# First-batch transposes into four PSUM banks, key-stack ones from POOL, one time factor of the state-space loop on VectorE

## The chip, the cores and the metric

The kernel runs on one NeuronCore of a Trainium2 chip. The metric is the device time of one execution in microseconds (us), lower is better. PE is TensorE (matmuls and transposes), DVE is VectorE, ACT is ScalarE, POOL is GpSimd, and SP is the engine that here only issues DMAs. The engines run their own instruction streams and meet only at semaphores.

## What is computed

A state-space convolution kernel makes 192 rows of 512 for each of 8 batches, 128 text rows are put behind them, and one transformer layer runs on the 320 rows of each batch. Cut to what matters:

```python
def reference(x, txt, ...):                       # x (8,192,64,2), txt (8,128,512)
    dtA = A * exp(log_dt)[:, None]                # A (192,64) complex
    C = x * (exp(dtA) - 1) / A                    # per batch, (8,192,64)
    K = 2 * real(einsum('chn,hnl->chl', C, exp(dtA[:, :, None] * arange(512))))
    h = concatenate([K, txt], axis=1)             # (8, 320, 512)
    n = layernorm(h)
    q, k, v = heads(n @ Wq.T, 32), heads(n @ Wk.T, 8), heads(n @ Wv.T, 8)   # head size 16
    h = h + softmax(q @ k.T / 4) @ v @ Wo.T + bo
    n = layernorm(h)
    gate, up = silu(qlinear(n, w_gate)), qlinear(n, w_up)   # ternary weights, 8-bit rows
    return h + qlinear(gate * up, w_down)
```

## The kernel before

The program has three parts, one after the other, each with hand-written instruction streams for every engine. Nothing schedules them: each engine takes its instructions in the order of the source, and a `wait_ge` holds everything behind it on that engine.

**The state-space part** (`ssm_phase`). The exponentials are split in two factors, so that K becomes a sum over 128 rows (64 states, real and imaginary) of a state factor times a time factor. A loop of NK = 6 rounds, written out on every engine, makes 16 heads a round in two halves, u = 0 and u = 1, of 8 heads for each of hh = 0 and 1. For each half DVE makes four state factors `fac[0]` and `fac[1]` (line 301, 128x512, one input in PSUM and one in SBUF), POOL makes four time factors `fac[2]` and `fac[3]` (line 198, both inputs in SBUF), and PE multiplies them in 64 pairs (line 432) into one PSUM bank, which ACT copies out (line 376). There is one buffer for each half: POOL and DVE may write half u of round k only when PE has done half u of round k-1, which they learn from the semaphore `s_k` (lines 194 and 297). PE waits for four increments of `s_fl` from DVE and four of `s_fu` from POOL ahead of each half (lines 426 to 428). From the third round on DVE adds one `bn_stats` of a text tile behind the factors of each half (line 313).

**The attention part** (`attention_phase`) begins with a prologue for the first batch. DVE takes moments of the first batch's rows, POOL makes their 1/standard deviation (`rstd`, line 1323, groups 0, 1 and 2: the first batch's rows, the text of the others, the state-space rows of the others), DVE normalises three row tiles into `xb` (line 1469), and PE turns them (`transpose_first`, line 895) in four chunks of 128 columns. All four chunks go through the same PSUM bank `PJ`: ACT copies a chunk to `xT` with three copies (`copy_x`, lines 1121 to 1127) and PE waits for that before the next chunk. Then PE projects keys (`project(0, 0, c)`, line 913, four chunks c of two matmuls each), then queries in four groups n = 1 to 4. Each projection is split in three bf16 terms: ACT rounds `PJ` (`part1`, line 1133), DVE takes the rest (`rest1`, line 1368), ACT rounds that (`part2`, line 1137), and POOL takes the last rest (`part3`, line 1299). SP stores the parts to DRAM and loads them again in another layout as the key stack `ks` and query stacks `qs`.

`ks` has 96 rows of parts and two rows of ones (rows `KR` to `KR + 1`), which meet the two rows of row maxima that are put in `qs` later. DVE writes those ones once into each of two buffers (lines 1486 and 1488); the text after that is written in the order

```python
aggregate(rest)
nc.vector.memset(ks[0][KR:KR + 2, :, :], 1.0)
offsets(2)
nc.vector.memset(ks[1][KR:KR + 2, :, :], 1.0)
for p in range(2):
    for unit in range(10):
        maximum(0, p, unit)
```

`aggregate(rest)` sets off POOL's `rstd(2)`, `offsets(2)` (line 1450) waits for it, and ACT's `normalise_rows` waits for the offsets. `maximum` (line 1375) is the row maximum of the score rows that PE makes with `rows` (line 834) in two PSUM buffers `R`; PE may be two rows ahead of DVE. The query projections n = 3 and 4 of the first batch stand between the `rows` of p = 0 and p = 1. ACT normalises and stores the rows of the other batches between those projections, and waits for the last of these stores before its first exponential (line 1162). From there a loop over the batches runs with everything of the next batches folded in.

**The feed-forward part** works on 20 tiles of 128 rows and begins when the last batch is done.

## Time and profile before

| | |
|---|---|
| median of 3 timed runs | 1020.68 us (1020.54 to 1022.09) |
| the profiled execution's own time | 1014.24 us |
| its span, first to last instruction | 1012.3 us |
| around the span | 1.9 us |
| granted TensorE clock, mean of the span | 0.934 of full speed |
| PE busy | 890.1 us (88%) |
| DVE busy | 719.9 us (71%) |
| ACT busy | 599.0 us (59%) |
| POOL busy | 205.8 us (20%) |
| chain that ended last | PE 69%, DVE 9%, ACT 4%, issue 3%, POOL 1% |
| state-space loop | 63.2 to 121.7 us of the span |
| first batch's prologue | 131.6 to 189.8 us of the span |

The profiled execution is 6.4 us shorter than the median of the timed runs. Times of day below are microseconds from the start of its span. A row of the timeline gives the start, the length and the engine of an instruction or of some like it in a row (x3), and in brackets how long the engine had been idle and which engine's work ended that. Busy shares are averages; what an edit is worth is read from the stage that it touches.

### The profile page before, as it was taken

To read this page: it belongs to the slowest core of one execution; us is meant where nothing else is said; L and a number is where in the kernel's file an instruction comes from. 1 tells how busy PE (TensorE), PEld (TensorE's weight loads), DVE (VectorE), ACT (ScalarE), POOL (GpSimd) and SP (SyncE) were. 2 spreads that over 40 slices of the span, in tenths; PEclk is the share of its full clock that TensorE was granted. 3 is DMA by queue.
4 is the path that set the end of the run, shared out by engine and by line. 5 is a ranking of instruction groups with operands and counts; after the bars stand their busy time and mean duration, and the time that the engine had idled before them with its cause. 6 is when DMAs were issued, how large, how long until landed. Compare 5 with 4: busy or idle time off the path is not lost.

```text
span 1012.3 us, 19918 instructions
## 1 busy us (share of the span) xinstructions
PE 890.1 (88%) x6758; PEld 453.7 (45%) x6778; DVE 719.9 (71%) x1560; ACT 599.0 (59%) x887; POOL 205.8 (20%) x272
## 2 busy tenths in 40 slices
PE   2238956899999998999999999998978999999996
PEld 2238833453454443444544544442224445555442
DVE  5876557667677775777776776767555888888872
ACT  5935345455665654656655556554633777777774
POOL 0039611001111110110110111100133343333320
PEclk9559977698999999999999999997789999999997
DMA  5094047335365664755663634436551222222211
GB/s 192 3 370 167 1 135 226 119 99 145 109 183 161 163 184 132 160 172 156 166 189 88 182 120 124 144 109 167 130 161 40 71 62 62 62 72 83 62 43 42
DMA packets 104648, 127.91 MB, mean 126 GB/s; under 512 B 36160, under 2 KB 69760, under 8 KB 104064
## 3 DMA queue, kind: packets, MB, share of 16 engines
q1 hardware_dynamic: 102208, 122.39, 41.8%
q10 hardware_dynamic: 2368, 4.59, 1.4%
q8 instruction: 41, 0.67, 0.3%
q14 instruction: 31, 0.25, 0.1%
HBM read 81.79 MB, written 38.54 MB: 119 GB/s over the span
## 4 chain that ended last, share of the span: by engine, by line
PE 69%; DVE 9%; ACT 4%; issue 3%; POOL 1%; DMA 1%; DVEq 0%; SPq 0%; ACTq 0%; POOLq 0%
PE attention_ST L1050 13%; PE attention_PJ L913 10%; PE attention_R L834 8%; PE attention_ST L854 8%; PE attention_OA L870 7%; PE attention_PJ L941 7%; PE attention_PJ L1066 7%; PE attention_OA L872 3%; DVE attention_mx L1375 3%; PE attention_PJ L921 2%; PE attention_PJ L885 1%; DVE room L1390 1%; PE attention_OA L1058 1%; PE attention_R L1058 1%; DVE attention_ho L1398 1%
## 5 line engine op out<-in xcount | busy, mean ns | idle before, releaser
L1375 DVE TENSOR_REDUCE attention_mx<-attention_R 128x1 f32<-128x320 f32 x640 | 282.1, 482 | 143.5 <-PE attention_R L834 140.3
L834 PE MATMUL attention_R<-attention_ks,attention_qs 96*128 96x320 bf16 x640 | 157.0, 313 | 21.6 <-DVE attention_mx L1375 12.8
L1162 ACT ACTIVATE attention_pr<-attention_ST 128x640 f32<-128x640 f32 x160 | 112.2, 703 | 96.7 <-PE attention_ST L854 94.7
L1162 ACT ACTIVATE room<-attention_ST 128x640 f32<-128x640 f32 x160 | 112.6, 705 | 89.0 <-PE attention_ST L854 82.2
L854 PE MATMUL attention_ST<-attention_qs,attention_ks 98*128 98x320 bf16 (+1 forms) x768 | 146.9, 313 | 1.3 <-ACT attention_pr L1162 0.8
L834 PEld LDWEIGHTS attention_R<-attention_ks,attention_qs 96*128 96x128 bf16 x640 | 56.2, 99 | 150.5 <-DVE attention_mx L1375 83.4
L1299 POOL TENSOR_TENSOR attention_qp<-attention_rr,attention_qp 128x320 bf16<-128x320 f32 x40 | 31.6, 791 | 356.0 <-ACT attention_qp L1137 356.0
L913 PE MATMUL attention_PJ<-attention_xw,wqT 128*128 128x320 f32 x256 | 93.8, 466 | 4.9 <-DVE attention_rr L1368 3.4
L1050 PE MATMUL attention_ST<-gT,room 128*128 128x512 bf16 x320 | 83.7, 385 | 3.5 <-DVE room L1534 3.5
L1537 DVE SCALAR_TENSOR_TENSOR attention_pr<-attention_ST,attention_sc,room 128x512 f32<-128x512 f32 x80 | 59.9, 749 | 32.7 <-ACT room L1286 31.3
L1050 PE MATMUL attention_ST<-uT,room 128*128 128x512 bf16 x320 | 83.0, 382 | 0.0
L1390 DVE RECIPROCAL room<-room 128x80 f32<-128x80 f32 x128 | 80.7, 639 | 0.0
L854 PEld LDWEIGHTS attention_ST<-attention_qs,attention_ks 98*128 98x128 bf16 (+1 forms) x768 | 58.6, 103 | 43.6 <-issue 17.0
L941 PE MATMUL attention_PJ<-woT,attention_aT 128*128 128x512 f32 x128 | 67.3, 631 | 3.5 <-DVE attention_ho L1403 2.3
L1286 ACT ACTIVATE room<-attention_ST,attention_sc 128x512 f32<-128x512 f32 x80 | 53.9, 674 | 22.7 <-PE attention_ST L1050 22.7
L1266 ACT ACTIVATE attention_pr<-attention_pr,cst,attention_sc 128x1024 f32<-128x1024 f32 x40 | 49.3, 1234 | 20.3 <-DVE attention_sc L1554 20.3
L1306 POOL TENSOR_TENSOR attention_aT<-attention_aT,room 128x256 f32<-128x256 f32 x32 | 23.5, 734 | 186.0 <-DVE room L1390 164.4
L913 PEld LDWEIGHTS attention_PJ<-attention_xw,wqT 128*128 128x128 f32 x256 | 43.3, 196 | 30.8 <-issue 15.9
L432 PE MATMUL ssm_pk<-ssm_facU,ssm_facL 128*64 128x64 f32 x384 | 29.5, 231 | 22.9 <-DVE ssm_e L301 18.9
L1050 PEld LDWEIGHTS attention_ST<-uT,room 128*128 128x128 bf16 x320 | 31.5, 99 | 38.4 <-issue 1.3
L1344 POOL TENSOR_TENSOR room<-room 128x512 f32<-128x512 f32 x20 | 25.4, 1268 | 114.4 <-DMA room<-h_scratch 114.4
L870 PE MATMUL attention_OA<-attention_pr,attention_vt 128*32 128x320 f32 x512 | 45.3, 464 | 1.3 <-issue 0.7
(217 smaller groups left out, 1485.8 us busy)
## 6 DMA issues: line engine op xcount, KB each, us to landing
attention_qs<-parts_scratch SPq DMA_DIRECT2D x192, 80.0 KB, 2.8
outs_scratch<-room SPq DMA_DIRECT2D x32, 320.0 KB, 2.7
room<-h_scratch SPq DMA_DIRECT2D x40, 256.0 KB, 3.0
parts_scratch<-attention_qp SPq DMA_DIRECT2D x40, 240.0 KB, 2.7
room<-outs_scratch SPq DMA_DIRECT2D x32, 160.0 KB
attention_aT<-outs_scratch SPq DMA_DIRECT2D x32, 160.0 KB
out_dram<-room SPq DMA_DIRECT2D x20, 256.0 KB, 3.0
room<-in_L_ffn_w_gate_dram SPq DMA_DIRECT2D x4, 1024.0 KB, 9.1
```

The source lines that it names most:

```text
L834: mm(R[:, k, 0:SEQ], qsf[p][0:KR, 128 * t:128 * t + 128], ks[par][0:KR, 2 * p + t // 10, :], start=True, stop=True).then_inc(c_m.sem, 1)
L854: ins = mm(o, ks[par][:, g, c0:c0 + cn], qs[p][:, GRP * gp + 2 * u + h, :], start=True, stop=True)
L870: mm(OA[32 * j:32 * j + 32, 0:SEQ], vt[par][:, ch, g, :], pr[p % 2][:, 2 * gp + ch, j, :], start=(ch == 0), stop=False)
L913: ins = mm(PJ[:, 0:SEQ], w, xT[:, c, 0:SEQ], start=(c == 0), stop=(c == 3))
L941: ins = mm(PJ[:], tokens, P["woT"][:, c, :], start=(c == 0), stop=(c == 3))
L1050: ins = mm(ps[n % 2], xqT[par][:, c, :], P[w][:, n, c::4, :], start=(c == 0), stop=(c == 3))
L1066: ins = mm(PD[:], hqT[par][:, 8 * h + k, :], dT[h][:, k, :], start=(h == 0 and k == 0), stop=(h == 1 and k == 7))
L1162: nc.scalar.activation(pr[p % 2][:, unit // 2, 2 * (unit % 2):2 * (unit % 2) + 2, :], ST[n % 2][:, :, 0:SEQ], ACT.Exp).then_inc(c_e.sem, 1)
L1286: A(sg[n % 2], PG[n % 2], ACT.Silu, scale=sc[par][:, SXG:SXG + 1]).then_inc(c_si.sem, 1)
L1375: nc.vector.reduce_max(mx[p % 2][:, t:t + 1], R[:, t % 2, 0:SEQ], axis=AX.X).then_inc(c_mr.sem, 1)
L1390: ins = nc.vector.reciprocal(part, part)
L1537: stn(hid[par][:, 512 * n:512 * n + 512], PU[n % 2], s(SXU), sg[n % 2], ALU.mult, ALU.mult).then_inc(c_mu.sem, 1)
```

## The change

There are three edits.

- **Transposes.** The four chunks of `transpose_first` go to four PSUM banks, `PF = [PJ, R[0], R[1], ST[0][0]]`, none of which is in use then. PE waits once for the rows, turns all four chunks, and waits chunk by chunk for ACT's copies in the key projection instead.
- **Ones.** POOL writes the two `ks` rows of ones, right behind `rstd(1)` and ahead of its first `part3`; DVE's two memsets go.
- **Time factor.** Of the eight time factors of a round of the state-space loop the last one (u = 1, hh = 1, v = 1) moves from POOL to DVE, behind DVE's state factors of that half, and it counts on DVE's semaphore. DVE's two `bn_stats` of a round both move to u = 0.

```diff
+        PF = [PJ[:], R[:, 0, :], R[:, 1, :], ST[0][:, 0, :]]
@@ transpose_first, project
                     if c == 0:
                         wait(pe, c_x, c_x.this(0))
-                    else:
-                        wait(pe, c_xT, c_xT.this(0, c))
                     for part, (t0, tn) in enumerate(((0, 96), (96, 96), (NH, 128))):
-                        ins = nc.tensor.transpose(PJ[:, t0:t0 + tn], xb[...], P["ident"][0:tn, 0:tn])
+                        ins = nc.tensor.transpose(PF[c][:, t0:t0 + tn], xb[...], P["ident"][0:tn, 0:tn])
...
-                    if c == 0:
+                    if first:
+                        wait(pe, c_xT, c_xT.this(b, c + 1))
+                    elif c == 0:
...
-                        project(0, n, c)
+                        project(0, n, c, first=n == 0)
@@ copy_x
-                        nc.scalar.copy(xT[:, c, 0:128], PJ[:, 0:128])
+                        nc.scalar.copy(xT[:, c, 0:128], PF[c][:, 0:128])
...
@@ POOL, attention part
                 rstd(0)
                 rstd(1)
+                pool.wait_ge(s_rs, 2)
+                for i, k in enumerate(ks):
+                    nc.gpsimd.memset(k[KR:KR + 2, :, :], 1.0).then_inc(s_mh, 1)
+                    pool.wait_ge(s_mh, i + 2)
                 part3(0, 0)
@@ DVE, attention part
                 aggregate(rest)
-                nc.vector.memset(ks[0][KR:KR + 2, :, :], 1.0)
                 offsets(2)
-                nc.vector.memset(ks[1][KR:KR + 2, :, :], 1.0)
@@ state-space loop
+        DVE_TIME_FACTOR = (1, HH - 1, 1)
+        LF, UF = 2 * HH, 2 * HH
+        def time_factor(eng, h, u, hh, v):
+            return eng.tensor_tensor(
+                fac[2 + v][:, u, hh, :].rearrange("p (h i j) -> p h i j", h=KSTEP, i=NI),
+                tb[:, v, 0, h, :].unsqueeze(3).to_broadcast([128, KSTEP, NI, 8]),
+                tb[:, v, 1, h, :].unsqueeze(2).to_broadcast([128, KSTEP, NI, 8]), ALU.mult)
@@ POOL
-                                nc.gpsimd.tensor_tensor(...).then_inc(s_fu, 1)
+                                if (u, hh, v) != DVE_TIME_FACTOR:
+                                    time_factor(nc.gpsimd, h, u, hh, v).then_inc(s_fu, 1)
@@ DVE, end of factors(k, u)
+                        if u == DVE_TIME_FACTOR[0]:
+                            hh, v = DVE_TIME_FACTOR[1:]
+                            time_factor(nc.vector, ..., u, hh, v).then_inc(s_fl, 1)
...
-                        t = bass.ds(k * 2 + u - 4, 1)
-                        nc.vector.bn_stats(P["st"][:, t, :], P["TX"][:, t, :])
+                        if u == 0:
+                            for j in range(2):
+                                t = bass.ds(k * 2 + j - 4, 1)
+                                nc.vector.bn_stats(P["st"][:, t, :], P["TX"][:, t, :])
@@ PE
-                        pe.wait_ge(s_fl, k * 8 + u * 4 + 4)
-                        pe.wait_ge(s_fu, k * 8 + u * 4 + 4)
+                        pe.wait_ge(s_fl, k * (2 * LF + 1) + u * (LF + 1) + LF)
+                        pe.wait_ge(s_fu, k * (2 * UF - 1) + u * (UF - 1) + UF)
```

How the instructions stand on PE from the first transpose to the key projection (`attention_xw` holds `xb` and `xT`), before:

```order
L895 MATMUL attention_PJ<-ident,attention_xw 128x96 x2
L895 MATMUL attention_PJ<-ident,attention_xw 128x128
L895 MATMUL attention_PJ<-ident,attention_xw 128x96 x2
L895 MATMUL attention_PJ<-ident,attention_xw 128x128
L913 MATMUL attention_PJ<-attention_xw,wkT 128x320 x4
```

The first two rows stand four times in all. On PE at the same place, after:

```order
L904 MATMUL attention_PJ<-ident,attention_xw 128x96 x2
L904 MATMUL attention_PJ<-ident,attention_xw 128x128
L904 MATMUL attention_R<-ident,attention_xw 128x96 x2
L904 MATMUL attention_R<-ident,attention_xw 128x128
L904 MATMUL attention_R<-ident,attention_xw 128x96 x2
L904 MATMUL attention_R<-ident,attention_xw 128x128
L904 MATMUL attention_ST<-ident,attention_xw 128x96 x2
L904 MATMUL attention_ST<-ident,attention_xw 128x128
L924 MATMUL attention_PJ<-attention_xw,wkT 128x320 x4
```

The order of the work is the same; only the bank of each chunk and the place of the waits differ.

On DVE from the last moments to the first maxima, with what each row waits for, before:

```order
L1445 BN_AGGR attention_mv<-st 96x2 x13
L1486 MEMSET attention_ks 2x2560
L1450 SCALAR_TENSOR_TENSOR attention_nb<-attention_mv,attention_rs 128x2x7 [waits attention_rstd_ready]
L1488 MEMSET attention_ks 2x2560
L1375 TENSOR_REDUCE attention_mx<-attention_R 128x1 [waits attention_scores_rows,attention_maxima_transposed]
```

On POOL from `rstd(1)` to the first `part3` rows, after:

```order
L1334 TENSOR_TENSOR attention_rs<-attention_rs,attention_mh 128x7 [waits attention_variances_offset]
L1342 MEMSET attention_ks 2x2560 [waits attention_rstd_ready]
L1342 MEMSET attention_ks 2x2560 [waits attention_exponents_set]
L1310 TENSOR_TENSOR attention_qp<-attention_rr,attention_qp 128x320 [waits attention_part2,attention_exponents_set]
L1310 TENSOR_TENSOR attention_qp<-attention_rr,attention_qp 128x320 [waits attention_part2] x2
```

The two memsets have moved from either side of the offsets on DVE to the place ahead of the first `part3` on POOL.

## Rows read from the trace of the kernel before

**Rows 1.** The page, part 4: shares of the chain that ended last, by engine.
```profile
PE 69%; DVE 9%; ACT 4%; issue 3%; POOL 1%; DMA 1%; DVEq 0%; SPq 0%; ACTq 0%; POOLq 0%
```

**Rows 2.** Timeline of POOL, end of round 2 and half u = 0 of round 3.
```profile
90.63 1.07 POOL L198 TENSOR_TENSOR ssm_e<-ssm_tb 128x512 f32 x1
92.06 1.07 POOL L198 TENSOR_TENSOR ssm_facU<-ssm_tb 128x512 f32 x1 [0.36 <-PE ssm_pk L432]
...
95.15 1.07 POOL L198 TENSOR_TENSOR ssm_e<-ssm_tb 128x512 f32 x1
```

**Rows 3.** Timeline of PE, first matmuls of two halves, u = 1 then u = 0.
```profile
91.94 0.34 PE L432 MATMUL ssm_pk<-ssm_facU,ssm_facL 128*64 128x64 f32 x4 [0.15 <-issue]
...
96.45 0.34 PE L432 MATMUL ssm_pk<-ssm_facU,ssm_facL 128*64 128x64 f32 x4 [0.57 <-POOL ssm_e L198]
```

**Rows 4.** Timeline of DVE, first state factor of two halves, u = 1 then u = 0.
```profile
96.14 0.69 DVE L301 TENSOR_TENSOR ssm_facL<-ssm_CD,ssm_t 128x512 f32 x1 [1.02 <-PE ssm_pk L432]
...
100.66 0.69 DVE L301 TENSOR_TENSOR ssm_facL<-ssm_CD,ssm_t 128x512 f32 x1 [1.43 <-PE ssm_pk L432]
```

**Rows 5.** Timeline of PE, first batch's transposes, key projection, first score rows.
```profile
136.43 0.80 PE L895 MATMUL attention_PJ<-ident,attention_xw 96*128 96x96 f32 x3 [4.04 <-DVE attention_xw L1469]
...
140.90 0.80 PE L895 MATMUL attention_PJ<-ident,attention_xw 96*128 96x96 f32 x3 [0.69 <-ACT attention_xw L1127]
142.39 3.84 PE L913 MATMUL attention_PJ<-attention_xw,wkT 128*128 128x320 f32 x8 [0.69 <-ACT attention_xw L1127]
...
160.25 0.45 PE L834 MATMUL attention_R<-attention_ks,attention_qs 96*128 96x320 bf16 x2 [2.94 <-DMA attention_qs<-parts_scratch]
...
164.34 0.85 PE L834 MATMUL attention_R<-attention_ks,attention_qs 96*128 96x320 bf16 x2 [3.10 <-DVE attention_mx L1375]
...
166.05 0.74 PE L834 MATMUL attention_R<-attention_ks,attention_qs 96*128 96x320 bf16 x2
...
167.65 0.74 PE L834 MATMUL attention_R<-attention_ks,attention_qs 96*128 96x320 bf16 x2
```

**Rows 6.** Timeline of ACT, the last of a chunk's three copies.
```profile
137.58 0.28 ACT L1127 COPY attention_xw<-attention_PJ 128x128 f32<-128x128 f32 x1
```

**Rows 7.** Timeline of DVE in the prologue.
```profile
146.78 0.49 DVE L1368 TENSOR_TENSOR attention_rr<-attention_PJ,attention_qp 128x320 f32<-128x320 f32 x1 [7.35 <-ACT attention_qp L1133]
...
150.30 0.49 DVE L1368 TENSOR_TENSOR attention_rr<-attention_PJ,attention_qp 128x320 f32<-128x320 f32 x1 [1.25 <-ACT attention_qp L1133]
...
158.34 2.19 DVE L1486 MEMSET attention_ks<- 2x2560 bf16 x1 [0.59 <-issue]
160.83 0.17 DVE L1450 SCALAR_TENSOR_TENSOR attention_nb<-attention_mv,attention_rs 128x14 f32<-128x14 f32 x1 [0.30 <-POOL attention_rs L1323]
161.59 2.19 DVE L1488 MEMSET attention_ks<- 2x2560 bf16 x1 [0.59 <-issue]
163.79 1.93 DVE L1375 TENSOR_REDUCE attention_mx<-attention_R 128x1 f32<-128x320 f32 x4
```

**Rows 8.** Timeline of POOL: a memset at the start, then the prologue.
```profile
0.73 0.20 POOL L65 MEMSET ident<- 128x128 f32 x1 [0.29 <-POOLq L1615]
...
135.21 1.64 POOL L1323 TENSOR_TENSOR attention_rs<-attention_rs,attention_mh 128x7 f32<-128x7 f32 x1
147.84 0.79 POOL L1299 TENSOR_TENSOR attention_qp<-attention_rr,attention_qp 128x320 bf16<-128x320 f32 x1 [10.99 <-ACT attention_qp L1137]
```

**Rows 9.** Busy time by stretch of 1 us: PE, PEld, DVE, ACT, POOL, granted clock, DMA share.
```profile
145.00:146.00 1.00, 1.00 (x4) 0.45 (x3) 0.00 (x0) 0.00 (x0) 0.00 (x0) 0.85 0.01 4
...
161.00:162.00 1.00, 0.24 (x1) 0.00 (x0) 0.41 (x1) 0.78 (x2) 0.00 (x0) 1.00 0.27 56
...
163.00:164.00 1.00, 0.00 (x0) 0.00 (x0) 0.99 (x2) 0.85 (x2) 0.00 (x0) 0.50 1.07 408
```

**Rows 10.** Timeline of ACT: rounding of the fourth projection, first exponential of the batches.
```profile
169.48 0.42 ACT L1133 CAST attention_qp<-attention_PJ 128x320 bf16<-128x320 f32 x1 [4.82 <-PE attention_PJ L913]
...
189.76 0.70 ACT L1162 ACTIVATE room<-attention_ST 128x640 f32<-128x640 f32 x1 [3.35 <-DMA xh_scratch<-room]
```

More of the change, by code:

```diff
@@ L891, in transpose_first, with project @@
                         wait(pe, c_x, c_x.this(0))
-                    else:
-                        wait(pe, c_xT, c_xT.this(0, c))
                     for part, (t0, tn) in enumerate(((0, 96), (96, 96), (NH, 128))):
-                        ins = nc.tensor.transpose(PJ[:, t0:t0 + tn], xb[0:tn, part, 128 * c:128 * c + 128], P["ident"][0:tn, 0:tn])
+                        ins = nc.tensor.transpose(PF[c][:, t0:t0 + tn], xb[0:tn, part, 128 * c:128 * c + 128], P["ident"][0:tn, 0:tn])
                     ins.then_inc(c_xp.sem, 1)
-                def project(b, n, c, par=0, has_before=False):
-                    if c == 0:
+                def project(b, n, c, par=0, has_before=False, first=False):
+                    if first:
+                        wait(pe, c_xT, c_xT.this(b, c + 1))
+                    elif c == 0:
                         if n == 0:
@@ L1120, in copy_x @@
                     if first:
-                        nc.scalar.copy(xT[:, c, 0:128], PJ[:, 0:128])
-                        nc.scalar.copy(xT[:, c, 128:HEAD], PJ[:, NH:SEQ])
-                        tail = PJ[:, 128:NH]
+                        nc.scalar.copy(xT[:, c, 0:128], PF[c][:, 0:128])
+                        nc.scalar.copy(xT[:, c, 128:HEAD], PF[c][:, NH:SEQ])
+                        tail = PF[c][:, 128:NH]
                     else:
```

5 lines of the change are left out of this document (1 added, 4 removed).

## The prediction

> **What bounds the kernel now.** I read the page's chain first: PE holds 69% of it [rows 1], nearly all inside the loop over the batches, which this change leaves alone. The edits lie in two short stretches ahead of that loop, so the next views are the timelines of those stretches, engine by engine. What links them to the end is one row: the batches begin with ACT's first exponential at 189.76, which waited for the last store of normalised rows [rows 10]. Nothing behind that point goes by the clock on the wall, so a microsecond gained on the way to it should be a microsecond off the end.
>
> In the state-space loop the reader should see who waits for whom. POOL takes about 1.03 us for a time factor, eight to a round, and yet idles 0.36 us ahead of half u = 0, until PE is done with the same half of the round before [rows 2]. PE in turn idles 0.57 us ahead of its half u = 0, until POOL's fourth factor, and only 0.15 us ahead of u = 1 [rows 3]. That is a closed ring through the one buffer of half u = 0: four factors from 92.06 to 95.15 + 1.07 = 96.22, 0.23 us until PE starts at 96.45, PE's half of about 3.9 us (91.94 to 96.45 - 0.57 = 95.88 is the length of one), and some 0.3 us until POOL goes again: 8.6 us a round. POOL's own work is 8 x 1.03 = 8.24 us, and 8.24 + 0.36 = 8.6 agrees. So the ring bounds the loop, not POOL's amount of work.
>
> In the prologue the chain is a ping-pong. The four chunks of transposes start 1.49 us apart (136.43 to 140.90 is three steps), 0.80 us of PE and 0.69 us of waiting for ACT's copies [rows 5], and the key projection starts at 142.39. DVE idles 7.35 us until that projection is rounded and 1.25 us until the next one [rows 7], so DVE's moments don't bound there. Later DVE does: POOL's `rstd(2)` ends, the offsets run at 160.83, then the second memset, and only at 163.79 the first maximum [rows 7], though PE's first score rows were there at 160.25 + 0.45 = 160.70. PE then idles 3.10 us until a maximum frees a buffer [rows 5].
>
> **The change, part by part.**
>
> *Time factor.* POOL loses 1.03 us a round, in half u = 1. The ring of half u = 0 keeps its four factors, so POOL's idle time grows from 0.36 to 1.39 us and the round stays at 8.6 us. Only the very last half (u = 1) can begin earlier, by at most the 0.15 us that PE idles ahead of such a half [rows 3]: 0 to 0.15, I take **0.1 us**. The cover on DVE: a factor is 0.69 us there [rows 4]. In u = 0 DVE gets one more `bn_stats` of that kind and idled 1.02 us behind it, so about 0.4 us stay; in u = 1 a `bn_stats` gives its place to the time factor, and the 1.43 us of idle time behind stay [rows 4]. The trace shows no DVE factor with both inputs in SBUF; bounds are 0.69 us and POOL's 1.07 us, and either fits. Queued behind it on DVE are only the next half's factors.
>
> *Transposes.* Of the 142.39 - 136.43 = 5.96 us the four waits go. Twelve transposes in a row cost at most 4 x 0.80 = 3.2 us, and less since the 0.80 holds the pipeline's tail once per chunk; if that tail is 0.3 us, 4 x 0.5 = 2.0 us. I take 2.6, so the key projection starts at 139.0, **3.35 us** earlier (2.75 to 3.95). ACT's copies are then beside PE's work: a chunk's copies end at 137.58 + 0.28 = 137.86, 0.6 us behind its last transpose [rows 5, 6], so the fourth chunk is there near 139.7, and the fourth pair of matmuls is due only three quarters into the projection, near 141.9. The projection's own length is the unknown: its 3.84 us ran at the lower clock level for 2.9 us and at the upper for 0.9 us, since the slice from 145 to 146 was granted 0.85 [rows 9]. I take the same 3.84. Wholly at the lower level it would be 2.9 + 2 x 0.9 = 4.7 (0.9 us worse), wholly at the upper 2.9 / 2 + 0.9 = 2.4 (1.4 us better). So this edit is worth 3.35, with bounds of 1.85 and 5.35. All that follows hangs on this projection: rounding, rests, the parts' stores and loads, the last moments, `rstd(2)`, the offsets.
>
> *Ones, taken from DVE.* The first memset lies beside POOL's `rstd(2)`, for which the offsets waited another 0.30 us [rows 7]: worth nothing. The second one is bare: without it the maximum runs at 160.83 + 0.17 + 0.05 = 161.05 in place of 163.79, **2.75 us**. What is late next is the query stack's load, whose score rows end at 160.70, 0.35 us earlier [rows 5]; it moves with the projection too. I count the 0.59 us ahead of the memset as part of it, since both memsets have it and no other DVE row around them does; without it the term would be 2.15.
>
> The Trainium skill, page "VectorE: DVE Perf Modes", section "Zero memsets can be issued as uint32 (trn2)", says that a memset takes one cycle per element whatever the type. At that page's 0.96 GHz an estimate for 2560 elements is 2.67 us, which would make the term 2.7, where the row's 2.19 alone would make it 2.15. The trace agrees with the page: 0.59 + 2.19 = 2.78, twice.
>
> *Ones, given to POOL.* POOL is free from 135.21 + 1.64 = 136.85 until the first `part3` [rows 8]. The nearest row is its own memset of 128 elements, 0.20 us, so 2560 take at most 4.0 us and two end by 145.0. With the earlier projection `part3` is due at 147.84 - 3.35 = 144.5, half a microsecond before. Behind it waits DVE's second rest, at 150.30 - 3.35 = 146.95, which needs `part3` done (145.0 + 0.8 = 145.8): hidden, with 1.1 us left. The far bound is POOL's two-input row, 0.79 us for 320 elements, hence 6.3 us each; that is a rival below.
>
> *Downstream.* Row normalisation on ACT follows the offsets and so gains only 3.35, not 6.1. But ACT idled 4.82 us before it rounded the fourth projection [rows 10], so 2.75 us less of that still leaves 2.07.
>
> *Sum:* 0.1 + 3.35 + 2.75 = 6.2 us. The profiled execution, 1014.24 with 1.9 us around its span, becomes 1008.0; it ran 6.4 us below the median of the timed runs, and I take the same 6.2 us from the median: 1020.68 - 6.2 = **1014.5 us**. With the bounds of the transposes it lies between 1013 and 1016.
>
> **The rivals.**
>
> *The clock keeps its upper level.* In the 3.10 us for which PE idles ahead of 164.34 the granted clock falls from 1.00 to 0.50 [rows 5, 9], and the next three units of score rows and query projection take 1.60 us each (166.05 to 167.65). With the memset gone PE hardly idles there. At the upper level DVE's two maxima bound a unit, 2 x 1.93 / 4 = 0.97 us [rows 7], so 3 x 0.63 = 1.9 us more are gained: 1012.6, and 1011 with an earlier rise in the key projection. Against: PE still idles 2.94 us right before, while the query stack loads.
>
> *The load binds.* If the query stack's landing at 160.25 does not move with the projection, because the DMA engines and not the parts set it, the maxima begin at 160.75: 163.79 - 160.75 + 0.1 = 3.1 us gained, 1017.5. For: PE's 2.94 us of idle time ended with that DMA. Against: SP issues these loads behind `part3`, which moves.
>
> *POOL's memsets are dear.* At 6.3 us each they end at 149.45, `part3` at 150.25, and DVE's second rest is 3.3 us late: 1017.8.
>
> *The loop gains.* If POOL's amount of work did bound the loop, a round could fall to PE's two halves, about 8.2 us: 0.4 x 5 = 2 us more, 1012.5. The idle 0.36 us speaks against it. This is also the test of whether the moved factor does anything.
>
> *Slower.* One mechanism: POOL's memsets at so high a price that `part3` eats all the gain. The second rest is late by 136.85 + 2m + 0.8 - 146.95 = 2m - 9.3 us for a memset of m. That exceeds the gain of 6.2 us by 2 us from m = 8.8 us on, more than twice the price of POOL's own memset row. At m = 10 it costs 10.7 - 6.2 = 4.5 us net: 1025.2.
>
> **How the numbers follow.** About 0.2%, 2.04 us, is what a measurement of this kernel can tell from no change. Forecast (1013 to 1016): 0.51. Clock kept: 0.20. Load binds: 0.10. Memsets dear: 0.09. Loop gains: 0.05. Slower: 0.05. The predicted time is the forecast's, 1014.5. The range runs from 1011.0 (clock kept, with an earlier rise) to 1018.3 (memsets dear, load binding) and leaves out the slower case and the tails. Within 0.2% lie some 0.04 of the dear memsets, 0.02 of the load and 0.01 of the forecast, together 0.07; slower 0.05; faster 0.88.
>
> **What the profile after would show.** Twelve transposes without a gap and the key projection starting near 139.0; ACT's copies beside them; two POOL memsets behind `rstd(1)` that end before DVE's second rest is due; no memset between the offsets and the first maximum, near 157.7; ACT's first exponential near 183.6. In the loop the same 8.6 us a round, with POOL idle 1.4 us in place of 0.36. Wrong would be a first maximum that waits for PE's score rows by more than half a microsecond, a `part3` that starts at a memset's end and delays the rest, or a first exponential that comes 6 us earlier while the end does not.

## The result and the profile after

The changed kernel took 1004.82 us in the median of five runs (1003.38 to 1005.97), the kernel before 1020.54 on the same chip; the ratio is 0.9857, with a 95% interval of 0.9834 to 0.9879. The prediction had the sign, not the size: 1014.5 us, at the lowest 1011.0. In three later comparisons the same two kernels stood at 0.9892, 0.9897 and 0.9903. Over those comparisons and two more the kernel before has a mean of 1017.5 us in 105 runs (1011.6 to 1024.8), and the changed one a mean of 1006.6 in 19 (1003.8 to 1012.0). So the change is worth some 11 us, and the forecast of 6.2 was short by nearly 5. The first comparison shows some 15; what made the kernel before 3 us slower there than its mean later stays open.

The chain's shares hardly moved, answering to [rows 1]:

```profile
PE 66%; DVE 9%; issue 4%; ACT 3%; DMA 2%; POOL 2%; SPq 1%; DVEq 0%; ACTq 0%; POOLq 0%
```

The timeline of PE in the prologue (columns: start, us, engine and line, operation, out<-in, shapes, count, and in brackets the idle time before and what ended it) answers to [rows 5]:

```profile
133.99 0.79 PE L904 MATMUL attention_PJ<-ident,attention_xw 96*128 96x96 f32 x3 [4.04 <-DVE attention_xw L1484]
134.57 1.27 PE L904 MATMUL attention_R<-ident,attention_xw 96*128 96x96 f32 x6
135.64 0.74 PE L904 MATMUL attention_ST<-ident,attention_xw 96*128 96x96 f32 x3
136.17 3.70 PE L924 MATMUL attention_PJ<-attention_xw,wkT 128*128 128x320 f32 x8
...
153.97 0.45 PE L845 MATMUL attention_R<-attention_ks,attention_qs 96*128 96x320 bf16 x2 [3.02 <-DMA attention_qs<-parts_scratch]
```

The twelve transposes run without a gap, and the key projection starts 2.18 us after the first of them, against 5.96 before. The last of ACT's twelve copies, answering to [rows 6], ends at 137.02, when the projection has run for 0.85 us:

```profile
136.74 0.28 ACT L1138 COPY attention_xw<-attention_ST 128x128 f32<-128x128 f32 x1
```

DVE's timeline, answering to [rows 7]:

```profile
140.42 0.49 DVE L1383 TENSOR_TENSOR attention_rr<-attention_PJ,attention_qp 128x320 f32<-128x320 f32 x1 [3.43 <-ACT attention_qp L1144]
...
154.46 0.17 DVE L1465 SCALAR_TENSOR_TENSOR attention_nb<-attention_mv,attention_rs 128x14 f32<-128x14 f32 x1 [3.08 <-POOL attention_rs L1334]
154.56 1.78 DVE L1390 TENSOR_REDUCE attention_mx<-attention_R 128x1 f32<-128x320 f32 x4
```

No memset stands between the offsets and the first maximum, and PE's score rows were there just ahead of it (153.97 + 0.45 = 154.42). POOL has the memsets now, answering to [rows 8]:

```profile
134.47 4.51 POOL L1342 MEMSET attention_ks<- 2x2560 bf16 x2
141.54 0.79 POOL L1310 TENSOR_TENSOR attention_qp<-attention_rr,attention_qp 128x320 bf16<-128x320 f32 x1 [2.57 <-ACT attention_qp L1148]
```

They take 2.25 us each and end at 138.98; the first `part3` comes 2.57 us later and waits for ACT, not for them. The first exponential, answering to [rows 10], has moved from 189.76 to 180.49:

```profile
180.49 0.70 ACT L1173 ACTIVATE room<-attention_ST 128x640 f32<-128x640 f32 x1 [3.36 <-DMA xh_scratch<-room]
```

In the state-space loop POOL's timeline shows the last factor of a round and the first of the next, to lay beside [rows 2]:

```profile
96.48 1.07 POOL L165 TENSOR_TENSOR ssm_facU<-ssm_tb 128x512 f32 x1
98.83 1.07 POOL L165 TENSOR_TENSOR ssm_facU<-ssm_tb 128x512 f32 x1 [1.28 <-PE ssm_pk L442]
...
107.35 1.07 POOL L165 TENSOR_TENSOR ssm_facU<-ssm_tb 128x512 f32 x1 [0.80 <-PE ssm_pk L442]
```

POOL idles 1.28 us ahead of one round, near the 1.4 of the forecast, and 0.80 ahead of the next, whose last factor took longer (the last section has its row). But the round is not the same: 107.35 - 98.83 = 8.52 us, where it was 100.69 - 92.06 = 8.63 (8.62 to 8.63 in all rounds). POOL's row before, the next of its kind behind those of [rows 2]:

```profile
100.69 1.07 POOL L198 TENSOR_TENSOR ssm_facU<-ssm_tb 128x512 f32 x1 [0.37 <-PE ssm_pk L432]
```

### The profile page after: what moved, and what is told of

The parts are those of the page before. It is cut to its first block, busy times and chain, and to the rows that moved or that the text cites. A ratio compares the mean times of both kernels' runs of the same rounds, so it can differ in the third digit from the quotient of the medians.

```text
span 1001.5 us, 19937 instructions
## 1 busy us (share of the span) xinstructions
PE 884.5 (88%) x6778; PEld 451.9 (45%) x6778; DVE 722.0 (72%) x1564; ACT 598.8 (60%) x887; POOL 205.6 (21%) x268
## 4 chain that ended last, share of the span: by engine, by line
PE 66%; DVE 9%; issue 4%; ACT 3%; DMA 2%; POOL 2%; SPq 1%; DVEq 0%; ACTq 0%; POOLq 0%
PE attention_ST L1061 12%; PE attention_PJ L924 10%; PE attention_R L845 8%; PE attention_ST L865 8%; PE attention_OA L881 7%; PE attention_PJ L952 7%; PE attention_PJ L1077 6%; PE attention_OA L883 3%; DVE attention_mx L1390 3%; PE attention_PJ L932 2%; PE attention_PJ L896 1%; SPq L685 1%; DVE room L1405 1%; PE attention_OA L1069 1%; DVE attention_ho L1413 1%
## 5 line engine op out<-in xcount | busy, mean ns | idle before, releaser
L1563 DVE TENSOR_REDUCE attention_sc<-attention_pr 128x1 f32<-128x2048 f32 x20 | 45.7, 2286 | 0.7
```

## The experiments

The gain of some 15 us in the first comparison stood against 6.2, so two theories were set against each other: 'sum', by which the three edits are three terms on one path, some 8 us by the marks of the traces, and the rest is a matter of the execution; and its rivals, 'edit' (one edit is worth far more than its marks) and 'systematic' (the change always gains behind the first exponential too).

### One edit at a time

Four kernels, measured side by side: the kernel before, unchanged, and each edit alone. The short diffs (the wording of the whole change is in the section on the change):

```diff
 e1_transposes
+        PF = [PJ[:], R[:, 0, :], R[:, 1, :], ST[0][:, 0, :]]
-                    else:
-                        wait(pe, c_xT, c_xT.this(0, c))
...
+                    if first:
+                        wait(pe, c_xT, c_xT.this(b, c + 1))
 e2_ones
+                    nc.gpsimd.memset(k[KR:KR + 2, :, :], 1.0).then_inc(s_mh, 1)
...
-                nc.vector.memset(ks[0][KR:KR + 2, :, :], 1.0)
-                nc.vector.memset(ks[1][KR:KR + 2, :, :], 1.0)
 e3_factor
+                                if (u, hh, v) != DVE_TIME_FACTOR:
...
+                        if u == DVE_TIME_FACTOR[0]:
```

> The kernel before, unchanged, for a second profile of it. Theory 'sum' (three terms on one path, and the changed kernel's surplus of some 5 us over them is the clock that the executions of before happened to be granted): same time as before, ratio 1.000, but its profile shows other granted clocks than the first one at the start of the state-space loop, in the key projection or at the start of the batches, and spans that differ by some microseconds for that reason alone. Theory 'edit' (one edit is worth some 9 us): the profile agrees with the first within 1 us at each of these places.

> Only the four chunks of transposes in four banks. Theory 'sum': the key projection ends 3.9 us earlier against the normalised rows, all behind it follows, the second memset stays: about -3.9 us, ratio 0.996. Theory 'edit', if this is the one: -9 us or more, ratio 0.991 or less.

> Only the rows of ones from POOL. Theory 'sum': the first maximum 2.9 us earlier against the offsets, -2.9 us, ratio 0.997. Theory 'edit', if this is the one, for instance since PE keeps the upper clock level in the fourth query projection: -9 us or more.

> Only the state-space loop: one time factor on DVE, both bn_stats of a round in half u = 0, PE's two waits with values of their own. Theory 'sum': a round at 8.5 us in place of 8.6 and an earlier last half, together -0.9 us, ratio 0.999. Theory 'edit', if this is the one: the loop is shorter by 2 us or more in its profile too, -5 us or more in all.

Measured: before unchanged 1017.74 us, ratio 0.9996 (0.9964 to 1.0027); transposes 1009.91, 0.9915 (0.9884 to 0.9946); ones 1013.17, 0.9961 (0.9935 to 0.9987); factor 1017.86, 0.9985 (0.996 to 1.001). No single edit is worth 9 us with any certainty: by these ratios of 1017.1 us they are worth 8.6, 4.0 and 1.5 us. The three add up to 14, but each carries some 3 us of uncertainty (the transposes' interval reaches from 5.5 to 11.8), so times alone don't settle it.

### One edit taken back

Four more kernels, measured side by side: the changed kernel unchanged, and with one edit undone (the diffs above, the other way round).

> The changed kernel, unchanged, for more executions. Theory 'sum' (some 8 us of the gain are the three edits, and the rest is the granted clock that the first executions of before lost and those of the changed kernel did not): its executions spread as those of before do, over 5 us or more, and the gain against before comes down to 8 to 10 us, ratio 0.990 to 0.992. Theory 'systematic' (the edits also move the work so that the clock falls less often): again within some 3 us and 13 to 15 us ahead, ratio 0.987 or less.

> The changed kernel without the edit of the state-space loop (transposes and ones only). Theory 'sum': 1 us behind the changed kernel, 7 us ahead of before, ratio 0.993. Theory 'systematic': the changed kernel's time within 2 us, since the gain hangs on the prologue.

> The changed kernel with the rows of ones on DVE as before (transposes and time factor). Theory 'sum': 2.8 us behind the changed kernel, 5 us ahead of before, ratio 0.995. Theory 'systematic': 5 us or more behind the changed kernel.

> The changed kernel with the transposes through one bank as before (ones and time factor). Theory 'sum': 3.9 us behind the changed kernel, 4 us ahead of before, ratio 0.996. Theory 'systematic': 8 us or more behind the changed kernel, since transposes alone gained 8.6 us.

Measured: unchanged 1006.52 us, 0.9892 (0.9867 to 0.9917); without the factor 1007.71, 0.9900 (0.9873 to 0.9927); without the ones 1009.01, 0.9913 (0.9889 to 0.9938); without the transposes 1011.55, 0.9942 (0.9919 to 0.9966). Taken back, the edits are worth 1.2, 2.5 and 5.0 us, 8.7 together. The changed kernel fell between what the two theories gave: 0.9892 lies between the 0.990 of 'sum' and the 0.987 of 'systematic', and the spread of its runs (2.75 us) is narrow as 'systematic' had it. In the two later repeats it was 7 and 8 us, as 'sum' had it.

The traces say more than the times. The table has a row for each profile, in us: the end of the normalised rows; from there to the key projection's first matmul; on to DVE's first rest; on to the first maximum; on to the first exponential; the time of that; and from it to the end of the span. The last rows are of kernels that come further down.

```
old transposes, ones on DVE
before        136.37  6.02  4.39  17.01  25.97  189.76  822.5
c0_before     135.50  5.99  5.19  17.01  26.42  190.11  825.7
e3_factor     135.90  6.01  4.93  17.01  26.15  190.00  826.4
u_before      135.42  6.01  5.18  17.01  26.40  190.02  825.6
e4_split      135.31  6.01  5.18  18.76  26.16  191.42  822.9
d_before      136.29  6.00  5.19  18.94  26.24  192.66  822.9
v_before      135.72  6.00  5.19  18.81  26.15  191.87  819.6
old transposes, ones on POOL
e2_ones       136.13  6.01  5.18  16.23  26.19  189.74  821.5
m_transposes  135.53  6.00  4.88  14.20  26.03  186.64  822.5
new transposes, ones on DVE
e1_transposes 136.86  2.24  4.61  17.01  26.12  186.84  826.2
m_ones        134.57  2.24  4.66  17.02  26.16  184.65  822.9
new transposes, ones on POOL
m_factor      136.12  2.25  4.50  14.14  25.69  182.70  826.1
after         133.93  2.24  4.25  14.14  25.93  180.49  821.0
a_again       135.37  2.24  3.37  14.14  26.65  181.77  823.8
a_third       134.22  2.25  4.48  14.13  25.84  180.92  822.5
a_fourth      134.91  2.25  4.69  14.14  26.17  182.16  822.4
u_after       134.50  2.24  4.65  14.14  26.06  181.59  825.8
d_after       134.44  2.24  4.52  14.14  26.11  181.45  822.2
v_after       135.37  2.25  3.36  14.14  26.66  181.78  819.1
v_second      135.52  2.24  3.36  14.14  26.65  181.91  820.6
```

Three things stand in it. The transposes are worth some 3.77 us in the second column in every profile, and the ones 2.87 in the fourth (17.01 to 14.14); e1_transposes alone has its first exponential some 3 us ahead of the kernels near 190, so no single edit is worth 9 us there, and 'edit' falls. The third column and the 18.8s of the fourth are not settled by the code: they go with the granted clock. And the last column differs by up to 7 us though no edit of the change touches the work behind the first exponential.

The clock first. Windows of d_before (PE, PEld, DVE, ACT, POOL busy, then granted clock, DMA share, GB/s):

```profile
145.00:146.00 1.00, 1.00 (x3) 0.67 (x2) 0.00 (x0) 0.00 (x0) 0.00 (x0) 0.50 0.00 0
...
151.00:152.00 1.00, 1.00 (x4) 0.53 (x2) 0.00 (x0) 0.00 (x0) 0.00 (x0) 0.53 0.06 18
152.00:153.00 1.00, 0.37 (x2) 0.00 (x0) 0.08 (x1) 0.43 (x1) 0.00 (x0) 1.00 0.00 0
```

There the clock goes from 0.50 to 1.00 (1.2 to 2.4 GHz) only near 152; in the kernel before as first profiled it was up in the window of 145 [rows 9]. After:

```profile
138.00:139.00 1.00, 1.00 (x3) 0.61 (x3) 0.00 (x0) 0.00 (x0) 0.98 (x1) 0.52 0.82 258
139.00:140.00 1.00, 0.87 (x4) 0.28 (x2) 0.00 (x0) 0.04 (x1) 0.00 (x0) 1.00 0.69 215
```

In the nine profiles with the old transposes, in which PE idled 0.69 us ahead of each chunk, it rose at 145 to 147 five times and at 150 to 152 four times (e4_split, d_before, v_before, e2_ones). In the eleven with the new ones it rose at 138 to 143 every time, always while the key projection ran; in the old order it did so in three of nine (before, e3_factor, m_transposes). The traces show this order of things, not its reason. The late rise costs the next projection 1.8 to 2.0 us (18.76 to 18.94 against 17.01, and 16.23 against 14.20). DVE's rows of d_before show it, the second rest at 152.92 - 147.48 = 5.44 us behind the first, against 3.52 in [rows 7]:

```profile
147.48 0.49 DVE L1368 TENSOR_TENSOR attention_rr<-attention_PJ,attention_qp 128x320 f32<-128x320 f32 x1 [8.13 <-ACT attention_qp L1133]
...
152.92 0.49 DVE L1368 TENSOR_TENSOR attention_rr<-attention_PJ,attention_qp 128x320 f32<-128x320 f32 x1 [3.16 <-ACT attention_qp L1133]
```

### Where the loop's 0.10 us a round comes from

```diff
+                pool.sem_inc(s_fu, 1)
                 pool.wait_ge(s_tab, 1)
...
-                        pe.wait_ge(s_fu, k * 8 + u * 4 + 4)
+                        pe.wait_ge(s_fu, k * 8 + u * 4 + 5)
```

> The kernel before, in which only the value that PE waits for on POOL's time factors is raised by one, and POOL counts one up ahead of its loop; all work and its order stay. PE's two waits for a half's factors then have different values and stand as instructions of their own, as they do in the changed kernel. Theory 'separate waits': the 0.10 us a round by which the state-space loop was shorter with the moved time factor comes from this (0.24 us from POOL's end to PE's start becomes 0.14): a round of 8.52 us in place of 8.62, the last normalised row about 0.4 to 0.5 us earlier than in the kernel before, ratio 0.999 to 1.000. Theory 'less POOL work': the round stays at 8.62 us, since POOL keeps its eight time factors.

Measured: 1014.27 us, ratio 0.998 (0.9958 to 1.0002). All work stays where it was, and the round is 8.52 us all the same. The link from POOL's fourth factor to PE's half took 0.23 us in [rows 2, 3] (96.22 to 96.45). POOL's timeline of e4_split there:

```profile
94.39 1.07 POOL L199 TENSOR_TENSOR ssm_e<-ssm_tb 128x512 f32 x1
...
99.82 1.07 POOL L199 TENSOR_TENSOR ssm_facU<-ssm_tb 128x512 f32 x1 [0.26 <-PE ssm_pk L433]
...
108.35 1.07 POOL L199 TENSOR_TENSOR ssm_facU<-ssm_tb 128x512 f32 x1 [0.25 <-PE ssm_pk L433]
```

And PE's, its first matmuls behind that factor:

```profile
95.59 0.34 PE L433 MATMUL ssm_pk<-ssm_facU,ssm_facL 128*64 128x64 f32 x4 [0.45 <-POOL ssm_e L199]
```

From 94.39 + 1.07 = 95.46 to 95.59 it is 0.13 us. POOL still has its eight factors (idle 0.25), so 'less POOL work' falls and 'separate waits' holds: in the kernels whose two waits have different values (e3_factor, m_ones, m_transposes, the changed kernel and this one) a round is 8.51 to 8.53 us and the link 0.12 to 0.14, in the others 8.62 to 8.63 and 0.23 to 0.26. How the waits are issued inside that link, no row shows.

### The stretch behind the first exponential

Of the six profiles whose last column is near 826, four (c0_before, e3_factor, u_before, u_after) have nearly all of it in one place, and e1_transposes 2 us of it: the way back of the loop over the batches. In m_factor it is elsewhere and was not followed up. The loop (`batches`) takes batches 1 to 4 in two passes and so goes back once, between batch 2 and batch 3. The rounds of the state-space part are loops of the same kind: PE and POOL run all six so, DVE and ACT the later ones; they are not written out round by round, as the section on the kernel before can be read. DVE's timeline of c0_before there:

```profile
395.43 0.69 DVE L1398 TENSOR_TENSOR attention_ho<-attention_PJ,attention_ho 128x512 f32<-128x512 f32 x1 [0.99 <-PE attention_PJ L941]
398.65 0.89 DVE L1375 TENSOR_REDUCE attention_mx<-attention_R 128x1 f32<-128x320 f32 x2 [2.53 <-issue]
```

Its windows (columns as above):

```profile
397.00:398.00 1.00, 1.00 (x8) 0.54 (x6) 0.00 (x0) 0.46 (x1) 0.00 (x0) 1.00 0.74 262
398.00:399.00 1.00, 0.09 (x1) 0.00 (x0) 0.35 (x1) 0.68 (x3) 0.00 (x0) 0.89 0.37 85
...
400.00:401.00 1.00, 1.00 (x7) 0.20 (x8) 0.83 (x3) 0.39 (x1) 0.00 (x0) 0.50 0.18 66
```

DVE starts nothing for 2.53 us, PE runs dry (busy 0.09), and the granted clock falls from 1.00 to 0.50. In the first profile of before the gap was there, 2.48 us on DVE and 1.71 on PE, and the clock stayed up (1.00 in each window from 395 to 400):

```profile
397.28 0.44 PE L834 MATMUL attention_R<-attention_ks,attention_qs 96*128 96x320 bf16 x2 [1.71 <-issue]
398.77 0.89 DVE L1375 TENSOR_REDUCE attention_mx<-attention_R 128x1 f32<-128x320 f32 x2 [2.48 <-PE attention_OA L840]
```

ACT's rounding of two key projections in a row, on either side of the way back, measures the cost. In the kernel before:

```profile
335.07 0.43 ACT L1133 CAST attention_qp<-attention_PJ 128x320 bf16<-128x320 f32 x1 [0.91 <-PE attention_PJ L913]
...
410.17 0.43 ACT L1133 CAST attention_qp<-attention_PJ 128x320 bf16<-128x320 f32 x1 [0.91 <-PE attention_PJ L913]
```

In c0_before:

```profile
334.91 0.43 ACT L1133 CAST attention_qp<-attention_PJ 128x320 bf16<-128x320 f32 x1 [0.91 <-PE attention_PJ L913]
...
414.87 0.43 ACT L1133 CAST attention_qp<-attention_PJ 128x320 bf16<-128x320 f32 x1 [0.91 <-PE attention_PJ L913]
```

In d_before, with VectorE's loop written out:

```profile
337.43 0.43 ACT L1133 CAST attention_qp<-attention_PJ 128x320 bf16<-128x320 f32 x1 [0.91 <-PE attention_PJ L913]
...
410.54 0.43 ACT L1133 CAST attention_qp<-attention_PJ 128x320 bf16<-128x320 f32 x1 [0.91 <-PE attention_PJ L913]
```

These are 75.10 us with the clock up, 79.96 with the fall, and 73.11 where DVE's way back is gone. Four kernels test this. First PE's loop written out, in both kernels:

```diff
-                batches(pe, step)
+                for b in range(NB):
+                    step(b, b % 2, lambda d, b=b: 0 <= b + d < NB, b)
```

> The kernel before, with PE's loop over the batches written out (eight batches in a row on PE alone; all other engines keep their loops), so that PE has no way back to the loop's head. In the traces so far PE idles there for 2.8 us with 'issue' as its reason (395.6 to 398.4 in the kernel before), and in three of the profiles the granted clock fell to 0.50 right behind it, at a cost of 2 to 4.7 us. Theory 'gap': that idle time is on the path and it is what lets the clock fall; without it the time falls by 2.8 us against the kernel before, by up to 7 where the clock would have fallen: ratio 0.993 to 0.997. Theory 'execution': the clock falls by the execution, whatever stands there: ratio 0.997, from the 2.8 us alone, with a fall of the clock still seen in the part of batch 2 to 3. Theory 'covered': the gap is hidden by DVE's maxima that are late too; ratio 1.000.

> The changed kernel with PE's loop over the batches written out in the same way. Theory 'sum' with 'gap': where neither kernel has the idle time at the loop's head, the change is worth what its marks show ahead of the first exponential, 8.4 us (1.1 in the state-space loop, 4.4 in the transposes, 2.9 in the ones), and no more: 8 to 9 us below the kernel before with the same loop written out. Theory 'systematic': the change makes something behind the first exponential faster by 3 to 6 us whatever the loop: 11 to 14 us below it.

Measured: 1018.31 us, 1.0005 (0.998 to 1.0031), and 1008.81, 0.9917 (0.9888 to 0.9947). 'Covered' holds, 'gap' falls as I had placed it: PE no longer goes back, yet idles until DVE's maximum, whose own 2.48 us remain, and the clock fell in both profiles. The two differ by 9.5 us, more than the 8 to 9 of 'sum' and less than the 11 of 'systematic'. Then VectorE's loop written out:

```diff
-                batches(dve, step)
+                for b in range(NB):
+                    step(b, b % 2, lambda d, b=b: 0 <= b + d < NB, None if 0 < b < NB - 3 else b)
```

> The kernel before, with VectorE's loop over the batches written out (PE and the others keep theirs). With PE's loop written out the idle stretch stayed, and its row named DVE: the first maximum behind the loop's way back waited 2.48 us for issue, and PE for that maximum. Theory 'DVE's way back': without it the maximum comes some 2 to 2.5 us earlier, PE does not idle there, and the granted clock does not fall behind it (2 to 5 us in the profiles in which it fell): ratio 0.993 to 0.997 to the kernel before, and the stretch from batch 2's key projection to batch 3's is 72.5 to 73.5 us in place of 75.1 to 80.6. Theory 'the group, not the loop': the stretch costs the same, another engine's loop takes its place; ratio 0.999 to 1.001.

> The changed kernel with VectorE's loop over the batches written out in the same way. Theory 'sum' with 'DVE's way back': neither kernel then has the idle stretch, and the change is worth what its marks show ahead of the first exponential: 8.4 us, 8 to 9 below the kernel before with the same loop written out; some 1002 to 1004 us. Theory 'systematic': 11 to 14 us below it.

Measured: 1015.84 us, 0.9978 (0.9952 to 1.0004), and 1004.29, 0.9878 (0.9842 to 0.9913). The stretch is 73.1 and 73.9 us, the gap is gone from DVE's rows and the clock stays up: 'DVE's way back' holds for the place. In time nothing is clear: the interval of d_before includes no gain, its column behind the first exponential is no shorter than that of before (822.9 and 822.5; from 700 to 740 its granted clock was 0.77, in before 0.85), and d_after had no changed kernel measured beside it. And the two still differ by 11.5 us, not 8 to 9, so my theory that this stretch makes up the rest fell. The table shows why: in that profile of the kernel before the late rise ahead of the first exponential had cost 1.9 us more, and the part behind it (822.9 and 822.2) was nearly equal. Last, the loop written out on all four engines, in both:

> The changed kernel with the loop over the batches written out on PE, ACT, POOL and VectorE. If VectorE's way back alone cost anything, this gives the time of the changed kernel with only VectorE's written out, within 1 us; if another engine's way back takes its place there, it is 1 to 3 us faster than that.

> The kernel before with the loop over the batches written out on PE, ACT, POOL and VectorE, so that no engine has a way back there. Theory 'prologue': what is left of the difference lies ahead of the first exponential, where the old order also lets the granted clock rise late in some executions: with neither kernel going back, the part from the first exponential to the end is the same within 1 us (819 to 820), the first exponential comes at 190 to 192.7, and the time is 9 to 11 us above that of the changed kernel written out in the same way. Theory 'systematic': the part behind the first exponential is 3 us or more longer than there.

> The changed kernel with the loop over the batches written out on the four engines, once more, on the chip of this call. From the first try (1001.65, 0.9854): 1000 to 1004 us, 2.5 to 4 below the changed kernel as it is.

> The changed kernel once more, unchanged, on the chip of this call. Theory 'sum' with 'execution': by its marks the first exponential again starts near 181, 8.4 us ahead of the kernels without the edits, and the ratio falls between 0.987 and 0.992, the rest of it made by where the granted clock falls. Theory 'systematic': 0.985 to 0.988, as in the first comparison (0.9857).

> The changed kernel once more, unchanged, beside the two versions written out: ratio 0.988 to 0.992 as in the two earlier repeats, 1004 to 1007 us.

Measured: changed kernel written out 1001.65 us, 0.9854 (0.9819 to 0.9889), and again 1001.18, 0.9845 (0.9807 to 0.9882); before written out 1012.25, 0.9941 (0.9916 to 0.9967); the changed kernel as it is 1005.77, 0.9897 (0.9866 to 0.9928), and 1006.55, 0.9903 (0.9869 to 0.9937). Without any way back the two kernels differ by 11.1 us, at the upper edge of the 9 to 11 of 'prologue', and behind the first exponential by nothing that shows (819.6 against 819.1 and 820.6). 'Prologue' holds, 'systematic' falls. The version written out is also some 5 us faster than the changed kernel, 1001.2 against 1006.55 on one chip; it needs nothing of the change, and gave the kernel before 4.4 us (1016.68 to 1012.25). Which of the four ways back gives this, the runs don't separate.

## Why the prediction was right or wrong

The mechanism held: three edits on one path ahead of the first exponential, with the rivals 'load binds', 'memsets dear', 'loop gains' and 'slower' refuted. The steps that failed are three terms of the sum. The state-space loop was put at 0.1 us, with PE's link of 0.23 us taken as fixed; it became 0.13, and the loop gave 1.1. The key projection's length and the clock's rise were put at no change; they gave 0.95 and 0.8. The twelve transposes were put at 2.6 us and took 2.18. Together these are 3.2 us of the 4.8 that the sum below lies above the forecast; another 1.5 lie behind the first exponential, and their cause stays open, as does that of the 4 us or so by which the first comparison was larger still.

*The sum.* From the table, in means: old transposes with ones on DVE seven profiles, the changed kernel and its written-out forms eight.

| step | forecast | measured | from |
|---|---|---|---|
| state-space loop | 0.1 | 1.1 | first column, 136.05 in eight profiles without the loop edit or split waits, 134.93 in eleven with the edit |
| transposes, to the key projection | 3.35 | 3.77 | 6.01 to 2.24 |
| key projection itself | 0 | 0.95 | 5.04 to 4.09 |
| second memset | 2.75 | 2.87 | 17.01 to 14.14 |
| late rise of the clock | not seen | 0.8 | 17.79 (mean of seven) less 17.01 |
| downstream to the first exponential | 0 | 0.0 | 26.21 and 26.26 |
| behind it | 0 | 1.5 | 823.7 and 822.2 |
| sum | 6.2 | 11.0 | timed: 1017.5 - 1006.6 = 10.9 |

The means take in kernels with loops written out, the timed figures do not, so that the two sums agree so closely is partly luck. The first columns of the two groups of kernels overlap (135.42 to 136.86 and 133.93 to 135.90): what the code gave there is four rounds at 0.10 us and 0.48 at the end, 0.9 us; the other 0.2 lies mostly in when the second round began, at 73.3 to 75.3.

*Time factor: wrong.* The step that failed is "some 0.23 us until PE starts" taken as fixed. The ring does bound the loop, as I wrote, and 'the loop gains' by POOL's amount of work is refuted by e4_split; but a link of the ring got shorter, because the changed counts gave PE's two waits different values. That is 0.10 us a round. A second piece lies at the end: from the first factor of the last full round that the trace shows to the end of the normalised rows it is 136.37 - 109.31 = 27.06 us in before and 133.93 - 107.35 = 26.58 in after, and 26.59 in e3_factor. e4_split, with the shorter link alone, has 135.31 - 108.35 = 26.96, so 0.10 of this is the last round's link; the other 0.38 comes with the factor that POOL no longer makes in the last half u = 1. PE's last round begins and ends so, before and after:

```profile
113.71 0.34 PE L432 MATMUL ssm_pk<-ssm_facU,ssm_facL 128*64 128x64 f32 x4 [0.57 <-POOL ssm_e L198]
...
121.47 0.29 PE L432 MATMUL ssm_pk<-ssm_e 128*64 128x64 f32 x4
```

```profile
111.63 0.34 PE L442 MATMUL ssm_pk<-ssm_facU,ssm_facL 128*64 128x64 f32 x4 [0.83 <-ACT ssm_KC L386]
...
119.03 0.29 PE L442 MATMUL ssm_pk<-ssm_e 128*64 128x64 f32 x4
```

Its two halves take 121.76 - 113.71 = 8.05 us and 119.32 - 111.63 = 7.69. I had allowed at most the 0.15 us of idle time in PE's row for that; the row understates what the wait cost.

*Transposes: mechanism right, size short.* The four waits went, and ACT's copies run beside the transposes. The 2.6 us for twelve transposes were 2.18. The projection's length, which I kept, came out 0.95 shorter in the means, but only 0.30 of that is against the profile that I read (4.39 to 4.09; four of the eight profiles of the changed kernel and its forms lie above 4.39). The other 0.65 is the other side, which I missed: in the old order the rise mostly comes later than in that profile, too late for the key projection in six of nine (5.18 or 5.19 in the third column), and where it comes latest the second projection pays 1.9 us as well. A profile of one execution showed the better case of a term that varies. How often the late rise comes in the timed runs is not shown; 0.8 is its share in seven profiles.

*Ones: right.* 2.87 against 2.75, so the 0.59 us ahead of DVE's memset do belong to it, as the prediction counted them. POOL's memsets were far below their bound (2.25 against 4.0) and hidden; 'memsets dear' and 'slower' needed 6.3 and 8.8 us.

*Downstream: right.* From the first maximum to the first exponential the means did not change. 'Clock keeps its upper level' came true in some executions and was worth little. In most profiles the fourth projection of the changed kernel still meets a fall, as in the first one (window of 156):

```profile
156.00:157.00 1.00, 1.00 (x5) 0.60 (x4) 0.49 (x2) 0.59 (x2) 0.00 (x0) 0.51 1.02 350
```

In m_factor, a_third and d_after the clock stayed up until 163 to 166. There the first exponential came 25.69, 25.84 and 26.11 us behind the first maximum, in the other profiles with new transposes and ones on POOL 25.93 to 26.66: 0.5 us less in the means, in place of 1.9.

'The load binds' fell: the query stack moved with the projection, and its score rows were there 0.14 us ahead of the maximum, nearer than the 0.35 that I had worked out.

*Behind the first exponential.* "A microsecond gained on the way should be a microsecond off the end" holds within what the executions scatter (819.1 to 820.6 for all forms without a way back). The 1.5 us in the table are a difference of means of profiles that scatter by 7. Like beside like, most of it goes: 825.6 and 825.8 with PE's loop written out, 822.9 and 822.2 with DVE's, 819.6 against 819.1 and 820.6 with all. Six of fifteen profiles with DVE's loop had a fall of the clock near the way back: three of kernels with neither ones nor new transposes (c0_before, e3_factor, u_before), one with the new transposes alone, and two with the whole change, u_after and, for 1.5 us, a_again:

```profile
390.00:391.00 1.00, 0.91 (x8) 0.35 (x11) 0.97 (x4) 0.08 (x1) 0.00 (x0) 1.00 0.40 148
391.00:392.00 1.00, 1.00 (x12) 0.42 (x12) 0.54 (x2) 0.62 (x1) 0.00 (x0) 0.61 0.00 0
392.00:393.00 1.00, 1.00 (x9) 0.12 (x2) 0.00 (x0) 0.00 (x0) 0.00 (x0) 0.50 0.03 5
```

None of the five profiles without DVE's way back had it; that is too few to show that the gap makes the clock fall. No run shows that the change has a part in this; it stays open.

*The base.* I subtracted from a median of three runs, 1020.68, which lies 3 us above the mean of the 105 later ones. From 1017.5 the forecast would have been 1011.3, still 4.7 above the changed kernel's 1006.6: the base doesn't explain the miss. But the 6.4 us between the profiled execution and that median, which I noted and passed over, were a sign: the 105 runs spread over 13 us, more than twice the forecast, and the intervals here are 0.2 to 0.4% wide on either side, where I took 0.2%. Two bounds were slips: with the transposes' own 1.85 and 5.35 the forecast runs from 1012.5 to 1016, not from 1013, and the 1018.3 at the range's end is worked out from no row.

## What to carry to other kernels

A ring is bounded by its links too: before calling an edit free, look whether it changes the values of the waits in the ring, and measure the round, not the busy time. Where PE's clock stands at its lower level, ask of each gap that an edit closes when the clock will rise then, and price both the early and the late rise; a single profile shows one of them. A loop's way back is worth trying to write out: here, on four engines, it gave 4 to 5 us, more than the ones or the time factor. On DVE alone it closed the idle stretch and gave nothing that is clear of the noise, so ask the end time too.

## What the runs showed of the hardware that was not expected

DVE's time factor, which reads two inputs in SBUF, took from 0.68 to 1.55 us; POOL's mostly take 1.07. DVE's timeline of the changed kernel, two rounds:

```profile
96.54 1.55 DVE L165 TENSOR_TENSOR ssm_e<-ssm_tb 128x512 f32 x1
...
104.94 0.68 DVE L165 TENSOR_TENSOR ssm_e<-ssm_tb 128x512 f32 x1
```

POOL's row beside the second of these:

```profile
105.00 1.55 POOL L165 TENSOR_TENSOR ssm_facU<-ssm_tb 128x512 f32 x1
```

Where DVE's starts just ahead of POOL's (104.94 and 105.00), DVE's is quick and POOL's takes 1.55 in place of 1.07; where POOL's runs already (96.48, shown with the result), DVE's takes 1.55. The Trainium skill, page "SBUF — State Buffer", section "Who interferes with whom", says that VectorE and GpSimd share a port pair under an exclusive lock; the trace agrees, with these numbers. The round from 98.83 to 107.35, with the slow factor in it, took 8.52 us like the others, so this cost nothing there.

Two waits of one engine that had the same value took 0.23 us from the last event to the start of the work, and with different values 0.13, with the rest unchanged. And a loop's way back kept DVE from starting anything for 2.5 us, on PE 1.7 us in the kernel before (its row at 397.28 names issue); in executions in which the granted clock fell there, the stretch took as much as 4.9 us more (79.96 - 75.10).
